# Causal attention scores of sixteen 8-wide heads, moved from the whole TensorE array to its two halves

## The chip, the cores and the metric

The kernel runs on one core of a Trainium2 chip. The metric is the device time of one execution in microseconds (us). A profiled execution also gives the span from its first to its last instruction.

## The reference

`x` is (8, 512, 128): eight sequences of 512 tokens. Four residual stages follow, each behind a layer norm:

```python
x = x + attn_a(layernorm(x))     # retention: r, k, v products, scan over time, rms norm, out product
x = x + ffn(layernorm(x))        # token mix, sigmoid(r) * (relu(k)^2 @ Wv)
x = x + attn_b(layernorm(x))     # 16 heads of width 8, causal, ALiBi
x = x + ffn(layernorm(x))        # the same weights again

# attn_b, per sequence (l = 512)
q, k, v = ...                                    # (16 heads, 512, 8) each, f32
scores = einsum('bhqd,bhkd->bhqk', q, k) / sqrt(8) - slope[h] * |pos_q - pos_k|, -inf where k > q
out = einsum('bhqk,bhkd->bhqd', softmax(scores), v)
out = out @ Wo.T + bo
```

## The kernel before

Everything is written for five engines by hand: PE (matmuls), ACT, DVE, POOL and SP (which issues the DMAs). Each engine runs its instructions in a fixed order and waits on semaphores. That order comes from tables: time is cut into iterations (one per sequence, b), each of four groups (g) of G = 4 heads, each of STEPS = 11 steps (k). In every step an engine emits what its table places there: the attention work through SLOT_STEP (an offset in steps from the start of a group) and the other stages through PE_STEP, ACT_STEP, DVE_STEP, POOL_STEP and SP_STEP (an offset from the start of a sequence, shifted by LEAD and DELAY_STEP). So the retention, ffn1, attention and ffn2 work of several sequences is laced between the head groups. A step is an order, not a time.

A head is only 8 wide. For accuracy q and k are split into three bf16 parts, and the six useful products of parts become 6 x 8 = 48 rows of a bf16 contraction (NSPLIT). More rows are put beside them: 12 of ALiBi bias (NBIAS), and, in 16-token stripes, 31 rows that push everything above the diagonal's stripe to -1e30, together 48 constant rows (NCONST). So `q_aug` and `k_aug` have 96 rows (MROW) for each of the 16 heads, and two more in the second pass (KROWS = 98). The split parts take a way through HBM: parts_to_dram (L494) writes them, parts_to_rows (L505) reads them back as rows of q_aug and k_aug.

For each group of four heads:

- **First pass** (`first_pass`, L1173): scores with queries on partitions, only to find the maximum of every query. Ten units (P1_UNITS), each filling one PSUM bank of 512 columns out of three (s1_bank); per unit one or two matmuls, then one matmul with an identity (`id_b`, 128 rows) that adds the causal mask to the diagonal blocks (L1183). DVE reduces each bank to maxima (`block_maxima`, L941 to L947, `group_maxima`, L953) and frees it.
- **Turn** (`turn_maxima`, L1188, at TURN_AT = 3): the negated maxima are transposed, cut into two bf16 parts by DVE (`copy_max_rows`, L963, L965) and written by two DMAs (`m_rows_in`, L483) into rows 96 and 97 of q_aug.
- **Second pass** (`second_pass`, L1203, from step 7): scores with keys on partitions, with the maximum already subtracted by those two rows. Eleven units (P2_UNITS) on two PSUM banks (s2_bank), no mask matmul. ACT takes the exponential of each (`exponentials`, L748) into `pt`.
- **Select** (`mask_diagonal`, L614): POOL zeroes what lies above the diagonal in the first 128 columns of each head's block of `pt`, four instructions per group.
- **Weigh** (`weigh_values`, L1219): f32 matmuls of `v_aug` (8 value columns and a column of ones, in a block of VW = 32) with `pt`; the four heads write the four 32-row strips of `o_bank`, so they use four 32-column strips of the array. Then ACT copies o_bank (`copy_o`, L754), PE turns it back into it (`turn_o`, L1226) and DVE divides by the sums (`normalise_o`, L970, L976).

The other PE work is in helpers: `to_channels` (L1079, one f32 matmul of 512 columns), `to_tokens` (L1084, four of 128), `turn` (L1069, four transposes), `turn_heads` (L1236), `sum_squares` (L1110) and `keep_busy` (L1075, filler matmuls of the KEEP_BUSY table, in the front and the tail only). Off PE, `mix` (L923) and `scan_state` (L886) are DVE's long instructions, and `residual_bias` (L597) one of POOL's. In the profile an f32 matmul shows as two entries, so four of them read x8.

## Time and profile before

| | before |
|---|---|
| time, median of 3 (lowest to highest) | 522.58 us (522.06 to 524.13) |
| time of the profiled execution | 524.08 us |
| its span | 522.3 us |
| PE busy | 471.6 us (90%) |
| PE weight loads busy | 295.6 us (57%) |
| DVE busy | 370.5 us (71%) |
| ACT busy | 294.0 us (56%) |
| POOL busy | 296.9 us (57%) |
| mean granted PE clock | 0.973 of 2.4 GHz |

Busy time is the union of an engine's instructions. Matmuls are pipelined, so their durations overlap: the distance between two starts, the pitch, says what one costs in a stream. A wait in the profile names the instruction that sat idle and the one that released it. The steady part runs from the first to the last turn of the maxima, 91 to 486 us.

### The profile page before, as it was taken

To read this page: it belongs to the slowest core of one execution; us is meant where nothing else is said; L and a number is where in the kernel's file an instruction comes from. 1 tells how busy PE (TensorE), PEld (TensorE's weight loads), DVE (VectorE), ACT (ScalarE), POOL (GpSimd) and SP (SyncE) were. 2 spreads that over 40 slices of the span, in tenths; PEclk is the share of its full clock that TensorE was granted. 3 is DMA by queue.
4 is the path that set the end of the run, shared out by engine and by line. 5 is a ranking of instruction groups with operands and counts; after the bars stand their busy time and mean duration, and the time that the engine had idled before them with its cause. 6 is when DMAs were issued, how large, how long until landed. Compare 5 with 4: busy or idle time off the path is not lost.

```text
span 522.3 us, 10070 instructions
## 1 busy us (share of the span) xinstructions
PE 471.6 (90%) x3646; PEld 295.6 (57%) x3646; DVE 370.5 (71%) x902; ACT 294.0 (56%) x542; POOL 296.9 (57%) x447
## 2 busy tenths in 40 slices
PE   7769788899999999899979998899989998999884
PEld 7658574464565555555555555555655554565454
DVE  7345418779699877888697959885888776879321
ACT  3112303467756676567656675567556775667821
POOL 3151754626778386847675667747693754327321
PEclk9879969899999999999999999999999998999999
DMA  8950162340216011610342032402150134000000
GB/s 177 141 81 19 48 197 60 93 114 2 60 30 176 3 53 31 172 33 3 82 126 78 3 82 61 123 3 75 34 158 3 52 93 121 2 9 16 16 8 20
DMA packets 30457, 34.67 MB, mean 66 GB/s; under 512 B 5892, under 2 KB 26756, under 8 KB 30212
## 3 DMA queue, kind: packets, MB, share of 16 engines
q1 hardware_dynamic: 29688, 33.51, 25.7%
q10 hardware_dynamic: 720, 0.53, 0.4%
q8 instruction: 29, 0.48, 0.4%
q14 instruction: 20, 0.16, 0.1%
HBM read 19.07 MB, written 14.68 MB: 65 GB/s over the span
## 4 chain that ended last, share of the span: by engine, by line
PE 51%; DVE 17%; POOL 16%; issue 8%; DMA 3%; ACT 3%; SPq 2%; POOLq 0%; DVEq 0%
PE o_bank L1219 10%; PE s_bank L1173 8%; PE s_bank L1203 8%; PE a_bank L1079 5%; POOL xn_ffn L414 4%; PE s_bank L1183 3%; PE c_bank L1079 3%; PE a_bank L1084 3%; PE c_bank L1084 2%; DVE xk_ffn L923 2%; POOL rstd_ffn L555 2%; DVE k_sb L886 2%; PE o_bank L1075 2%; DVE xr_ffn L923 2%; PE o_bank L1226 2%
## 5 line engine op out<-in xcount | busy, mean ns | idle before, releaser
L748 ACT ACTIVATE pt<-s_bank 128x512 f32<-128x512 f32 (+1 forms) x352 | 188.5, 559 | 91.0 <-PE s_bank L1203 90.1
L614 POOL TENSOR_SCALAR_AFFINE_SELECT pt<-pt 128x512 f32<-128x512 f32 x128 | 85.9, 679 | 121.3 <-ACT pt L748 121.1
L1173 PE MATMUL s_bank<-k_aug,q_aug 96*128 96x384 bf16 (+3 forms) x512 | 123.0, 302 | 14.8 <-DVE bmax L947 5.8
L1203 PE MATMUL s_bank<-q_aug,k_aug 98*128 98x256 bf16 (+3 forms) x512 | 126.8, 301 | 4.0 <-DMA q_aug<-m_rows 3.0
L947 DVE TENSOR_REDUCE bmax<-s_bank 128x4 f32<-128x512 f32 x128 | 83.0, 683 | 41.1 <-PE s_bank L1183 41.1
L941 DVE TENSOR_REDUCE negm<-s_bank 128x1 f32<-128x512 f32 x128 | 85.1, 681 | 21.8 <-PE s_bank L1183 21.8
L1173 PEld LDWEIGHTS s_bank<-k_aug,q_aug 96*128 96x128 bf16 x512 | 45.5, 98 | 78.7 <-issue 23.2
L1219 PE MATMUL o_bank<-pt,v_aug 128*32 128x512 f32 (+3 forms) x1024 | 89.6, 445 | 0.1
L1183 PE MATMUL s_bank<-mask_b,id_b 128*128 128x256 bf16 (+1 forms) x320 | 81.0, 253 | 0.0
L1203 PEld LDWEIGHTS s_bank<-q_aug,k_aug 98*128 98x128 bf16 x512 | 45.4, 98 | 39.1 <-ACT pt L748 7.8
L943 DVE TENSOR_REDUCE negm<-s_bank 128x2 f32<-128x512 f32 x64 | 42.0, 683 | 4.2 <-PE s_bank L1183 4.2
L1219 PEld LDWEIGHTS o_bank<-pt,v_aug 128*32 128x32 f32 x1024 | 23.5, 109 | 28.1 <-issue 17.0
L1075 PEld LDWEIGHTS o_bank<-ones_f 128*128 128x128 f32 x262 | 35.8, 220 | 3.1 <-issue 2.0
L1075 PE MATMUL o_bank<-ones_f 128*128 128x128 f32 x262 | 36.4, 303 | 1.1 <-POOL ones_f L540 1.1
L1183 PEld LDWEIGHTS s_bank<-mask_b,id_b 128*128 128x128 bf16 x320 | 31.2, 98 | 7.0 <-issue 2.7
L414 POOL TENSOR_SCALAR xn_ffn<-x,nmean_ffn,rstd_ffn 128x128 f32<-128x128 f32 x52 | 22.7, 447 | 1.6 <-PE c_bank L1069 0.3
L754 ACT ACTIVATE o_sb<-o_bank 128x512 f32<-128x512 f32 x32 | 19.2, 600 | 7.4 <-PE o_bank L1219 7.4
L923 DVE SCALAR_TENSOR_TENSOR xr_ffn<-dx_ffn,mu_sb,xnt_ffn 128x512 f32<-128x512 f32 x16 | 14.6, 913 | 11.5 <-POOL dx_ffn L579 11.5
L588 POOL TENSOR_TENSOR x<-dx_ffn,x 128x512 f32<-128x512 f32 x8 | 10.3, 1288 | 20.0 <-DVE dx_ffn L930 19.8
L1079 PE MATMUL a_bank<-xnt_retention,wa 128*128 128x512 f32 x38 | 20.1, 611 | 0.5 <-ACT k_sb L680 0.4
L579 POOL TENSOR_TENSOR dx_ffn<-xnt_ffn 128x512 f32<-128x512 f32 x16 | 16.3, 1032 | 7.0 <-ACT xnt_ffn L675 7.0
L1226 PE MATMUL o_bank<-id_f,o_sb 128*128 128x128 f32 x128 | 19.4, 273 | 1.0 <-ACT o_sb L754 1.0
(168 smaller groups left out, 722.1 us busy)
## 6 DMA issues: line engine op xcount, KB each, us to landing
q_dram<-qparts SPq DMA_DIRECT2D x48, 128.0 KB, 2.4
k_dram<-kparts SPq DMA_DIRECT2D x48, 128.0 KB, 2.4
q_aug<-q_dram SPq DMA_DIRECT2D x32, 192.0 KB, 3.3
k_aug<-k_dram SPq DMA_DIRECT2D x32, 192.0 KB, 3.9
x_in<-x SPq DMA_DIRECT2D x8, 256.0 KB, 4.4
out<-dx_ffn SPq DMA_DIRECT2D x8, 256.0 KB, 2.5
q_aug<-aug_q SPq DMA_DIRECT2D x2, 768.0 KB
k_aug<-aug_k SPq DMA_DIRECT2D x2, 768.0 KB
```

Source lines behind the costliest of these rows:

```text
L414: last = eng.tensor_scalar(xn[k][:, t, :], SRC[k][b % 2][:, t, :], nmean[k][:, t:t + 1], rstd[k][:, t:t + 1], ALU.add, ALU.mult)
L614: pool.affine_select(out=blk, in_=blk, compare_op=ALU.is_ge, fill=0.0, base=0, pattern=[[0, G], [1, P]], channel_multiplier=-1).then_inc(m ...
L748: act.activation(pt[s % 2][:, a:a + n], s2_bank[(g + i) % 2][:, 0:n], ACT.Exp).then_inc(exp_done, 1)
L941: dve.tensor_reduce(negm[nxt][:, h, 3:4], bank[:], AX.X, ALU.max, negate=True).then_inc(s1_free, 1)
L943: dve.tensor_reduce(negm[nxt][:, h:h + 2, 1:2].rearrange("p h o -> p (h o)"), bank[:].rearrange("p (h k) -> p h k", h=2), AX.X, ALU.max, n ...
L947: dve.tensor_reduce(bmax[nxt][:, h].rearrange("p a c -> p (a c)")[:, 2:], bank[:].rearrange("p (j k) -> p j k", j=NT), AX.X, ALU.max).then ...
L1075: pe.matmul(bank[:, 0:P], ones_f[:], ones_f[:], start=True, stop=True)
L1079: pe.matmul(bank[:], weight, src, start=True, stop=True).then_inc(signal, 1)
L1173: pe.matmul(bank[:, col:col + n], q_aug[p][0:MROW, head, q * P:(q + 1) * P], k_aug[p][0:MROW, head, 0:n], start=(col == 0), stop=False)
L1183: pe.matmul(diagonals, id_b[:], mask, start=False, stop=True).then_inc(s1_full, 1)
L1203: last = pe.matmul(s2_bank[(g + i) % 2][:, c * w:(c + 1) * w], k_aug[p][0:KROWS, G * g + h, j * P:(j + 1) * P], q_aug[p][0:KROWS, G * g + ...
L1219: last = pe.matmul(o_bank[VW * h:VW * (h + 1), j * P:T], v_aug[p][:, j, G * g + h, :], pt[s % 2][:, a:a + w], start=(j == 0), stop=(j == N ...
```

## The change

- **Operands on halves.** The 31 stripe rows go. An operand has 48 + 12 = 60 rows (NKEY) in the first pass and 62 (KROWS) in the second. Heads h = 0, 1 of a group lie in partitions 0 to 63, heads 2, 3 in 64 to 127 (`half_of`), so q_aug and k_aug hold two heads per slot and have 8 slots instead of 16.
- **Side by side.** A new function `scores` emits the matmuls of one first-pass unit and one second-pass unit in turns, then both masks. P1_UNITS and P2_UNITS are ordered so that in every step these two lie in different halves. Scores of steps k and k + 1 are emitted together in the even step.
- **Masks.** The causal mask is the product of two 64-row matrices (`mq_b`, `mk_b`, twice stacked), in the first pass as mq by mk, in the second as mk by mq. The second pass gets its own mask matmul in each unit; POOL's select is gone. The operands of the mask are 2^43 and 2^-43 against -2^82 and -2^-4.
- **Second-pass units.** Ten of 512 columns: the 384-column and the 128-column blocks of one head share a bank. PT_AT and PT_STEP move the blocks in `pt`, and the values are weighed in the order 0, 1, 3, 2.
- **Two groups in one o_bank.** A head's 8 value columns and ones column stand in columns 0 to 15 of its 32 for even groups and 16 to 31 for odd ones, the rest zero (`value_columns`); the odd group adds onto the even one. Copy, turn and normalise of o happen once per pair of groups (NP = 2 per sequence), on 8 heads. `head_of` says which heads a group holds.
- **DMAs.** The maxima rows take four DMAs per group instead of two, the operand rows four instead of two, each of two heads that are not neighbours in HBM. The constant rows loaded at the start are 12 and 14 per half instead of 48 and 50.
- **Tables.** STEPS is 12, TURN_AT 4; all step tables, delays and fillers are set anew. `attention_residual` also waits for the ffn2 result of the sequence before.

```diff
-P1_UNITS = [[(h, 3)] for h in range(G)] + [[(0, 1), (1, 1)], [(2, 1), (3, 1)]] + [[(h, 0), (h, 2)] for h in range(G)]
-P2_UNITS = [(0, [h]) for h in range(G)] + [(1, [h]) for h in range(G)] + [(2, [0, 1]), (2, [2, 3]), (3, [0, 1, 2, 3])]
+P1_UNITS = [[(0, 3)], [(2, 3)], [(1, 3)], [(3, 3)], [(0, 1), (1, 1)], [(2, 1), (3, 1)],
+            [(0, 0), (0, 2)], [(2, 0), (2, 2)], [(1, 0), (1, 2)], [(3, 0), (3, 2)]]
+
+P2_UNITS = [[(2, 0)], [(0, 0)], [(3, 0)], [(1, 0)],
+            [(2, 1), (2, 3)], [(0, 1), (0, 3)], [(3, 1), (3, 3)], [(1, 1), (1, 3)], [(2, 2), (3, 2)], [(0, 2), (1, 2)]]
...
-STEPS = 11
-TURN_AT = 3
+STEPS = 12
+TURN_AT = 4
+
+def unit_at(k):
+    if k < TURN_AT:
+        return k
+    return k - 2 if k >= TURN_AT + 2 else None
...
 SLOT_STEP = {
-    "second pass": 7,
-    "mask 0": 11,
-    "mask 1": 14,
-    "mask 2": 14,
-    "mask 3": 14,
-    "weigh values 0": 14,
-    "weigh values 1": 17,
-    "weigh values 2": 20,
-    "weigh values 3": 20,
-    "copy o": 20,
-    "turn o": 22,
-    "normalise o": 23,
+    "second pass": 10,
+    "weigh values 0": 17,
+    "weigh values 1": 19,
+    "weigh values 2": 21,
+    "weigh values 3": 21,
+    "copy o": 23,
+    "turn o": 25,
+    "normalise o": 25,
 }
...
 KEEP_BUSY = {
-    "retention k 0": 9,
+    "retention k 0": 5,
...
-    "first pass 0": 29,
+    "first pass 0": 26,
...
                 for r in range(2):
-                    sp.dma_start(dst[MROW + r:MROW + r + 1, G * g:G * g + G, :]
-                                 .rearrange("o h (i q) -> o (h i) q", q=P),
-                                 m_rows[p][r][:]).then_inc(m_loaded[p], 16)
+                    for u in range(2):
+                        row = HALF * u + NKEY + r
+                        sp.dma_start(dst[row:row + 1, 2 * g:2 * g + 2, :].rearrange("o h (i q) -> o (h i) q", q=P),
+                                     m_rows[p][r][2 * NT * u:2 * NT * (u + 1)]).then_inc(m_loaded[p], 16)
...
+            def first_pass(b, g, i, n):
...
+                h, q = P1_UNITS[i][n]
+                col, cols = sum(P * (before + 1) for _, before in P1_UNITS[i][:n]), P * (q + 1)
+                row, slot = half_of(h), slot_of(ng, h)
+                pe.matmul(s1_of(b, g, i)[:, col:col + cols], q_aug[p][row:row + NKEY, slot, q * P:(q + 1) * P],
+                          k_aug[p][row:row + NKEY, slot, 0:cols], start=(n == 0), stop=False)
+            def mask_first_pass(b, g, i):
+                h, q = P1_UNITS[i][0]
+                pe.matmul(diagonals(s1_of(b, g, i), P1_DIAGONALS[q]), mq_b[half_of(h):half_of(h) + HALF, :],
+                          mask_blocks(mk_b, h, P1_DIAGONALS[q]), start=False, stop=True).then_inc(s1_full, 1)
...
+            def scores(b, g, k):
+                unit = unit_at(k) if live(NG * b + g + 1) else None
+                passes = [(*slot, i) for i in range(N2) for slot in due(SLOT_STEP["second pass"] + i, b, g, k)]
+                for n in range(2):
+                    if unit is not None:
+                        first_pass(b, g, unit, n)
+                    for slot in passes:
+                        second_pass(*slot, n)
+                if unit is not None:
+                    mask_first_pass(b, g, unit)
+                for *_, i in passes:
+                    mask_second_pass(i)
...
                 for at, s, g, k in slots(b):
+                    if k % 2 == 0:
+                        scores(b, g, k)
+                        scores(b, g, k + 1)
+                    for n in range(NT):
+                        for slot in due(SLOT_STEP[f"weigh values {n}"], b, g, k):
+                            weigh_values(*slot, n)
+                    for slot in due(SLOT_STEP["turn o"], b, g, k):
+                        if slot[2] % 2:
+                            turn_o(*slot)
                     if k == TURN_AT and live(s):
                         turn_maxima(s, b, g)
```

## Rows read from the trace of the kernel before

**Rows 1.** Busy us (and count) of PE, PEld, DVE, ACT, POOL; clock, DMA share, GB/s.

```profile
91.00:486.00 395.00, 372.23 (x3002) 219.47 (x3002) 318.31 (x748) 257.28 (x481) 247.80 (x368) 0.99 0.23 62
```

**Rows 2.** The turn of the maxima: ns min/median/max, first and last start.

```profile
L1188 PE MATMUL s_bank<-id_f,negm x32: 269/272/274, 91.0 to 486.0; 128*16 128x128 f32 x32
```

**Rows 3.** Waits, the largest for PE: total us, times, longest us.

```profile
ACT pt L748 <- PE s_bank L1203: 90.1, 110, 2.9
```

**Rows 4.** Timeline of PE: start, us, instruction, and the idle time before it.

```profile
226.74 0.39 PE L1173 MATMUL s_bank<-k_aug,q_aug 96*128 96x128 bf16 x2 [0.82 <-DVE negm L943]
226.97 0.27 PE L1183 MATMUL s_bank<-mask_b,id_b 128*128 128x256 bf16 x1
227.09 0.38 PE L1203 MATMUL s_bank<-q_aug,k_aug 98*128 98x512 bf16 x1
227.39 0.86 PE L1219 MATMUL o_bank<-pt,v_aug 128*32 128x256 f32 x16
...
229.70 0.38 PE L1173 MATMUL s_bank<-k_aug,q_aug 96*128 96x512 bf16 x1
229.91 0.22 PE L1183 MATMUL s_bank<-mask_b,id_b 128*128 128x128 bf16 x1
229.97 0.33 PE L1203 MATMUL s_bank<-q_aug,k_aug 98*128 98x384 bf16 x1
```

**Rows 5.** Granted clock of PE in 40 slices of the span, in tenths.

```profile
PEclk9879969899999999999999999999999998999999
```

**Rows 6.** The chain that ended last, 455 to 486 us: start, us, what.

```profile
455.57 0.99 PE o_bank L1219 x8
...
457.17 0.86 PE c_bank L1079 x2
...
458.91 0.23 PE s_bank L1203 x4
459.14 0.78 PE o_bank L1219 x8
...
460.57 0.89 PE c_bank L1084 x8
...
462.56 0.79 PE o_bank L1219 x16
463.35 0.32 PE s_bank L1173 x2
...
475.18 0.44 PE o_bank L1226 x4
```

**Rows 7.** Groups of instructions: busy us, mean ns, idle before and its releaser.

```profile
L748 ACT ACTIVATE pt<-s_bank 128x512 f32<-128x512 f32 x224 | 130.3, 598 | 69.6 <-PE s_bank L1203 69.0
L614 POOL TENSOR_SCALAR_AFFINE_SELECT pt<-pt 128x512 f32<-128x512 f32 x128 | 85.9, 679 | 121.3 <-ACT pt L748 121.1
...
L748 ACT ACTIVATE pt<-s_bank 128x384 f32<-128x384 f32 x128 | 59.8, 490 | 21.4 <-PE s_bank L1203 21.0
...
L976 DVE TENSOR_TENSOR o_tm<-o_bank,rsum 128x128 f32<-128x128 f32 x32 | 9.3, 291 | 1.5 <-PE c_bank L1236 0.4
...
L963 DVE CAST m_rows<-s_bank 16x128 bf16<-16x128 f32 x32 | 8.7, 272 | 3.3 <-PE s_bank L1188 2.8
```

**Rows 8.** A mix and the scan on DVE: ns min/median/max, first and last start.

```profile
L923 DVE SCALAR_TENSOR_TENSOR xk_ffn<-dx_ffn,mu_sb,xnt_ffn x16: 743/747/1760, 35.0 to 512.8; 128x512 f32<-128x512 f32 x16
...
L886 DVE TENSOR_TENSOR_SCAN k_sb<-dcol,kvw x8: 1224/1647/1701, 19.2 to 370.3; 128x512 f32<-128x512 f32 x8
```

**Rows 9.** Issues of the maxima rows on SP: ns of one issue, min/median/max.

```profile
L483 SPq DMA_DIRECT2D q_aug<-m_rows x64: 502/576/1600, 92.2 to 487.5; - x64
```

**Rows 10.** The same DMAs: KB each, median us from issue to landing.

```profile
q_aug<-m_rows SPq DMA_DIRECT2D x64, 4.0 KB, 1.7
```

**Rows 11.** The chain that ended last, in the front: start, us, what.

```profile
13.55 2.01 PE o_bank L1075 x18
...
70.01 8.39 PE o_bank L1075 x58
```

More of the change, by code:

```diff
@@ L90, with head_of, slot_of, half_of @@
+def head_of(g, h):
+    return G * 2 * (g // 2) + 2 * h + g % 2
+def slot_of(g, h):
+    return 2 * g + h % 2
+def half_of(h):
+    return HALF * (h // 2)
+SLOT_STEP = {
+    "second pass": 10,
[6 more added lines that the diff above has]
+    "normalise o": 25,
 }
 SP_STEP = {
-    "parts q": 8,
-    "parts k": 16,
-    "operand rows 0": 19,
-    "operand rows 1": 29,
+    "parts q": 5,
+    "parts k": 14,
+    "operand rows 0": 17,
+    "operand rows 1": 18,
@@ L98 @@
     "operand rows 2": 24,
-    "operand rows 3": 22,
-    "load": 21,
+    "operand rows 3": 19,
+    "load": 38,
     "store": 48,
@@ L133 @@
 ACT_STEP = {
[L134 to L143 removed]
+    "copy turned retention": 6,
+    "copy k": 7,
+    "tanh r": 11,
+    "square u": 16,
+    "copy turned ffn1": 27,
+    "ffn tanh ffn1": 31,
+    "ffn relu ffn1": 35,
+    "square relu ffn1": 35,
+    "copy turned attention": 1,
+    "project q": 5,
     "project k": 8,
[L145 to L146 removed]
+    "copy v": 12,
+    "copy o t": 13,
     "copy turned ffn2": 23,
[L148 to L150 removed]
+    "ffn tanh ffn2": 29,
+    "ffn relu ffn2": 39,
+    "square relu ffn2": 41,
 }
 DVE_STEP = {
[L153 to L155 removed]
+    "normalise retention": -2,
+    "normalise ffn1": 21,
+    "normalise attention": -1,
     "normalise ffn2": 20,
[L157 to L167 removed]
+    "statistics retention": -13,
+    "scan state": 13,
+    "gate state": 14,
+    "mean square": 17,
+    "retention residual": 19,
+    "mix ffn1": 29,
+    "gate ffn ffn1": 37,
+    "statistics attention": -7,
+    "attention residual": 15,
+    "mix ffn2": 27,
+    "gate ffn ffn2": 43,
 }
@@ L315, in build @@
         bw_in, weights_in, aug_in = sem("bw_in"), sem("weights_in"), sem("aug_in")
-        fills, ones_set = sem("fills"), sem("ones_set")
+        fills, values_set = sem("fills"), [sem(f"values_set{p}") for p in range(2)]
         decay_steps, table_steps = sem("decay_steps"), sem("table_steps")
@@ L806, in _ @@
         def _(dve):
[L807 removed]
+            dve.memset(v_aug[0][:], 0.0).then_inc(values_set[0], 1)
+            dve.wait_ge(values_set[0], 1)
+            dve.memset(value_columns(0)[:, :, :, HD], 1.0).then_inc(values_set[0], 1)
             for p in range(2):
@@ L1189, in turn_maxima, with second_pass @@
                     .then_inc(s1_full, 1)
[L1191 to L1193 removed]
+            def second_pass(s, b, g, i, n):
+                blocks = P2_UNITS[i]
                 p = (s // NG) % 2
[L1195 to L1206 removed]
@@ new lines, in second_pass, with mask_second_pass @@
+                h, j = blocks[n]
+                col = sum(WIDTH[before] for _, before in blocks[:n])
+                row, slot = half_of(h), slot_of(g, h)
+                pe.matmul(s2_bank[i % 2][:, col:col + WIDTH[j]], k_aug[p][row:row + KROWS, slot, j * P:(j + 1) * P],
+                          q_aug[p][row:row + KROWS, slot, j * P:T], start=(n == 0), stop=False)
+            def mask_second_pass(i):
+                h, j = P2_UNITS[i][0]
+                pe.matmul(diagonals(s2_bank[i % 2], P2_DIAGONALS[j]), mk_b[half_of(h):half_of(h) + HALF, :],
+                          mask_blocks(mq_b, h, P2_DIAGONALS[j]), start=False, stop=True).then_inc(s2_full, 1)
@@ L1217, in weigh_values @@
                 for h in range(G):
-                    a = PT_AT[j] + w * h
-                    last = pe.matmul(o_bank[VW * h:VW * (h + 1), j * P:T], v_aug[p][:, j, G * g + h, :],
-                                     pt[s % 2][:, a:a + w], start=(j == 0), stop=(j == NT - 1))
+                    a = PT_AT[j] + PT_STEP[j] * h
+                    last = pe.matmul(o_bank[VW * h:VW * (h + 1), j * P:T], v_aug[p][:, j, head_of(g, h), :],
+                                     pt[s % 2][:, a:a + w], start=(n == 0 and g % 2 == 0),
+                                     stop=(n == NT - 1 and g % 2 == 1))
                 last.then_inc(pv_done, 1)
             def turn_o(s, b, g):
-                reach(pe, o_copied, b, g + 1, NG)
+                reach(pe, o_copied, b, g // 2 + 1, NP)
                 for t in range(NT):
```

334 lines of the change are left out of this document (146 added, 188 removed).

## The prediction

> **What bounds the kernel now.** I read the window over the steady part first [rows 1]. Between the first and the last turn of the maxima (one per group of four heads, 32 in all) lie 395.0 us [rows 2], so one group takes 395.0 / 31 = 12.74 us, and what the change can give must come from this period: before it lie 91 us of front, behind it 36 us of tail. In the same window PE is busy for 372.2 us (94%), DVE for 318.3, ACT for 257.3 and POOL for 247.8 [rows 1]: per group 12.0, 10.27, 8.30 and 7.99. Next, the waits: the longest sums are those of the other engines for PE, as ACT's for second-pass scores, 90.1 us in 110 pieces [rows 3], while PE is left with 23 us of idle time in 395. Last, the timeline and the chain of PE, which give the pitch (start to start) that a busy figure hides: a 512-column bf16 score takes 0.22 us, a mask of 128 or 256 columns 0.06 or 0.11 us, and scores of both passes follow each other without a hole [rows 4]. PE's order is the bound. The granted clock reads 9 tenths or more in nearly all slices behind the front [rows 5], 0.99 as a mean of the window [rows 1].
>
> PE's demand for one group, by pitches. Scores: each pass has ten banks' worth of 512 columns, 20 x 0.22 = 4.4. Masks of the first pass: 4 x 0.06 + 6 x 0.11 = 0.9. Weighing the values: 0.99 + 0.78 + 0.79 = 2.57 [rows 6]. Turn o, four transposes, 0.44 [rows 6]; turn maxima, one, 0.11. The rest comes per sequence: seven 512-column products of 0.86, seven four-block products of 0.89, five turns of 0.44 [rows 6] and about 0.4 for the square sums, 14.9, or 3.7 per group. Sum: 5.3 + 2.57 + 0.55 + 3.7 = 12.1 of 12.74; 5% is lost to waits and changes.
>
> **The change part by part.**
>
> *Scores on two halves.* The matmuls keep their columns and their number (16 per pass and group), but contract over 60 or 62 rows that lie in partitions 0 to 63 or 64 to 127, and neighbours in PE's order lie in different halves. Second-pass masks are added: 4 x 0.06 + 6 x 0.11 = 0.9. Laid end to end that is 5.3 + 0.9 = 6.2 us; perfectly side by side 3.1. No row shows two row halves at once. The nearest rows are the weighing, four heads on four strips of 32 columns: eight f32 passes of 512 columns take 0.99 us where two alone take 0.86 [rows 6], so strips do overlap, for 15% more. I take 3.1 x 1.1 = 3.4. Weight loads: four pairs of load and 128-column matmul go by in 0.23 us, 0.057 each [rows 6]; 52 loads per group are 3.0, so they don't set a higher bound than the columns.
> The Trainium skill (TensorE: Matmul & The Clock Gate, Measured speedup vs the span model) gives 3.07x for four row tiles instead of 4x; the same share for two tiles would make the scores some 4.0 us, as an estimate, and the period about 0.6 longer.
>
> *Changes of the array's shape.* PE now goes from halves to the whole array and back at every double step. The nearest price is the change between whole array and 32-column strips. Into it: the score at 227.09 should end its stream at 227.31, the weighing starts at 227.39, 0.08 later [rows 4]. Out of it: a 128- and a 384-column score take 0.33 where 0.22 is usual [rows 6], 0.11 more. There are six double steps per group; three have a weighing beside them, where changes existed, so I count six to eight new ones at about 0.09, 0.6 us. Bounds: 0 (a gain is excluded, a change can't save columns) and 12 x 0.16 = 1.9 (the whole tail of a matmul, 0.38 of duration less 0.22 of pitch [rows 4]).
> The Trainium skill says that a change of tiling mode drains TensorE (TensorEngine Tiling (Array Packing), Key Properties); by that rule this term exists, and the trace has it at 0.08 to 0.11 us.
>
> *Two groups in one o_bank.* The zeroed half of each 32-column value block lets the odd group add into the same bank. Weighing keeps its matmuls. Turn o is done for one group of two: 0.44 becomes 0.22 on PE. Copy o halves in number (512 columns, as an exponential, 0.598), and so does normalise o, whose multiplication of 0.291 [rows 7] gets twice as wide, and whose reciprocal costs about as much; DVE saves about 0.18 per group, ACT 0.30.
>
> *Second pass in ten banks instead of eleven.* All exponentials are 512 wide: ten of 0.598 for seven of 0.598 and four of 0.49 [rows 7]: 6.15 becomes 5.98.
>
> *No select on GpSimd.* Four per group, 679 ns each [rows 7]: POOL falls by 2.7, from 8.0 to 5.3. It isn't the bound, so directly this gives nothing, but one link less stands between exponential and weighing. One of DVE's mixes takes 743 ns at least and 1760 at most, the scan 1224 and 1701 [rows 8]; I read the upper values as work beside POOL's; a shorter POOL brings some of that back, 0 to 0.3 per group; I take 0.1.
>
> *Demand after.* PE 3.4 + 0.6 + 2.57 + 0.22 + 0.11 + 3.7 = 10.6. DVE 10.27 - 0.18 - 0.1 = 10.0: the ten reductions per group stay as they are. ACT 8.30 - 0.17 - 0.30 = 7.8. POOL 5.3.
>
> *Waits.* Before, the bound of 12.1 stood 15% above the next engine and the period came out 5% above it. Now PE and DVE lie close, and PE, which works in a fixed order, fills both s2 banks and two of three s1 banks in one double step. While DVE is away on a mix or a scan of up to 1.7 us [rows 8], reductions stand still, and PE waits for one already now, 0.82 us in one place [rows 4]; behind that wait stand the second pass, hence ACT. So I take 6% on 10.6: **11.25 us per group**.
>
> *The rows of the maxima.* m_rows_in issues four DMAs instead of two on SP, 0.576 each [rows 9], before the next second pass. Chain: turn 0.27 [rows 2], two copies 0.6 [rows 7], three issues 1.7, landing 1.7 [rows 9, 10], 4.3 us. PE does about five steps in between, 5 x 0.94 = 4.7. Covered by 0.4; without that cover it costs what it overruns, per group. SP's issues per sequence: 16 of these, 16 operand rows (eight before) and 12 parts, at 0.576 each 25 us of 45, so SP isn't a bound. What is queued behind m_rows_in are the parts and operand rows, placed steps ahead of their use. The operand rows move the same bytes in pieces of two heads with a step between, so 1 KB runs instead of 4; DMA is 23% busy [rows 1], so this is hidden; if it weren't, the cover is the steps between the operand rows (17 to 24) and their first pass (from 36 on).
>
> *Front and tail.* In front of the first pass stand 58 filler matmuls to 78.4 us [rows 11]; 26 x 2 instead of 29 x 2 at 0.147 give 0.9, and 5 fillers instead of 9 in front of the first k product up to 0.9 (the chain passes through them [rows 11]; the weights' copies come right behind, so I take 0.6). The constants of the operands shrink from 1.5 MB per buffer to 0.4; no compute engine waits for them in the rows, nothing. The tail, 36 us, is a chain of single steps that the change leaves; one exponential less, 0.6. The moved steps of the other stages: between -2 and +3, taken as zero. Front and tail: -2.1.
>
> *Sum.* (12.74 - 11.25) x 31 = 46.2. Span 522.3 - 46.2 - 2.1 = 474.0. The profiled execution took 524.08 around its span of 522.3, 1.5 above the median of 522.58, so the median lies 0.3 above the span: **474.3**.
>
> **The rivals.**
> *Overlap nearly free, DVE bounds.* If shape changes cost nothing, PE needs 10.0, equal to DVE, and with 4% of waits the period is 10.4: 522.3 - 72.5 - 2.1 + 0.3 = 448. For it: strips overlap well in the trace. Against: DVE's long pieces already stop PE.
> *Hand-over takes the place of the columns.* Both s2 banks are filled at once, and two exponentials (1.2 us) must end before the next pair; or the maxima rows arrive late by 0.5. Six waits of 0.15 per group on top: 12.1, so 522.3 - 19.8 - 2.1 + 0.3 = 501. For it: PE's other work between double steps is (10.6 - 4.0) / 6 = 1.1 us, just short of the pair. Against: the work is uneven only at some steps.
> *Every change drains in full.* 12 x 0.16 instead of 0.6 gives PE 11.9, period 12.6, time 516. The measured 0.08 to 0.11 speaks against it.
> *The halves don't run side by side.* Then the change adds 0.9 of masks and 0.6 of changes for nothing: PE 6.2 + 0.6 + 6.6 = 13.4, at the same 5% of loss 14.1, time 522.3 + 42 - 2 = 563; without the changes' price 544. The place is the score block of each double step; the point from which it decides is 12.04 - 6.6 - 0.6 = 4.8 us of scores per group: if less than a fifth of the 6.2 is hidden, the kernel is slower. For it: no row has two row halves, and all of today's scores go one after the other. Against: the strips. A variant without its own time: with less work in PE the granted clock falls to its lower level, 1.2 GHz, in stretches, as in the front, where PE waits for chains of single steps and slices read 6 or 7 tenths [rows 5]; at 10.6 of 11.25 PE stays as busy as now.
>
> **How the numbers follow.** Forecast (460 to 490) 0.50; DVE bounds (445 to 460) 0.17; hand-over (490 to 508) 0.18; full drains (508 to 519) 0.06; halves in series (over 525) 0.07; 0.02 for a time near today's. The range leaves out about 2 in 10: 449 to 504. A difference under 0.5%, 2.6 us, can't be told from none. Faster by more 0.90, within 0.03, slower 0.07.
>
> **What would show it.** In PE's timeline, two 512-column scores of different halves starting almost together: right for the overlap; pitches of 0.22 between them: wrong. The window between first and last turn of the maxima: 31 x 11.25 = 349 us, DVE busy near 310 of it, POOL near 165. In the waits, PE waiting for DVE's reductions and ACT's exponentials in larger pieces, hardly for m_rows. The first score after a change of shape starting about 0.1 late. First turn of the maxima near 88 us, tail near 35. The forecast falls if the maxima rows or ACT show up as PE's main wait, or if the granted clock reads below 0.95 in the middle.

## The result and the profile after

The changed kernel takes 495.39 us (median of four, 494.33 to 502.25) against 523.01 for the kernel before in the same comparison: a ratio of 0.946, 95% interval 0.943 to 0.950. The forecast was 474.3 with a range of 449 to 504. The sign and the range held; of the gain of 48 us some 28 came, and the time lies in the stretch of the hand-over rival (490 to 508), not in that of the forecast (460 to 490). One of the four executions, the one of 502.25, was in a slower state, and the ratio leaves it out. The profiled execution took 494.36 us with a span of 492.5.

The page's busy times and its row of granted clocks, for the kernel after:

```profile
PE 441.0 (90%) x3824; PEld 240.8 (49%) x3824; DVE 359.2 (73%) x871; ACT 269.1 (55%) x494; POOL 210.2 (43%) x320
...
PEclk9969898779999999999989998999999999999997
```

The steady part, as in [rows 1] and [rows 2]: busy times of PE, weight loads, DVE, ACT and POOL with counts, clock, DMA share and GB/s; then the turn of the maxima.

```profile
83.00:456.50 373.50, 352.12 (x3249) 175.04 (x3247) 308.32 (x717) 234.60 (x438) 164.55 (x247) 0.97 0.24 67
```

```profile
L1221 PE MATMUL s_bank<-id_f,negm x32: 273/277/382, 82.8 to 456.5; 128*16 128x128 f32 x32
```

Here the gain splits. The first turn comes at 82.8 instead of 91.0: 8.2 us in the front. From there to the last turn it is 373.7 instead of 395.0: 21.3 us, a period of 12.05 instead of 12.74. The tail is 36.0 instead of 36.3. DVE is at 308, POOL at 165 and ACT at 235, close to what was worked out (310, 165, 7.8 per group or 242). PE is still busy for 94% of the window, although it has less to do.

One double step in PE's timeline after (start, us, instruction), with the first-pass scores at L1209, the second-pass scores at L1240 and their masks at L1215 and L1246:

```profile
242.21 0.39 PE L1209 MATMUL s_bank<-k_aug,q_aug 60*128 60x512 bf16 x1
242.21 0.39 PE L1240 MATMUL s_bank<-q_aug,k_aug 62*128 62x512 bf16 x1
242.43 0.22 PE L1215 MATMUL s_bank<-mk_b,mq_b 64*128 64x128 bf16 x1
242.44 0.22 PE L1246 MATMUL s_bank<-mq_b,mk_b 64*128 64x128 bf16 x1
242.49 0.38 PE L1240 MATMUL s_bank<-q_aug,k_aug 62*128 62x512 bf16 x1
242.50 0.38 PE L1209 MATMUL s_bank<-k_aug,q_aug 60*128 60x512 bf16 x1
242.71 0.22 PE L1246 MATMUL s_bank<-mq_b,mk_b 64*128 64x128 bf16 x1
242.72 0.22 PE L1215 MATMUL s_bank<-mk_b,mq_b 64*128 64x128 bf16 x1
242.86 0.33 PE L1270 MATMUL o_bank<-id_f,o_sb 128*128 128x128 f32 x1
```

Two 512-column scores start in the same instant, and the next pair follows 0.28 us later (0.22 for the score, 0.06 for the mask). In [rows 4] one such score and its mask alone took that. The halves overlap without loss. The last pair of masks, started at 242.72, has streamed by 242.77; the transposes on the whole array start at 242.86, 0.09 later.

The waits after (waiting engine and line, releaser: total us, times, longest), as in [rows 3]. A wait of the weight load and one of its matmul often cover the same time, so the two are not added:

```profile
ACT pt L770 <- PE s_bank L1246: 100.9, 72, 5.0
...
PEld s_bank L1240 <- ACT pt L770: 30.7, 69, 1.0
...
PEld s_bank L1209 <- DVE bmax L972: 17.0, 38, 1.3
...
PEld s_bank L1209 <- DVE negm L968: 12.9, 18, 1.4
...
PEld s_bank L1240 <- DMA q_aug<-m_rows: 7.3, 10, 2.3
PE s_bank L1240 <- DMA q_aug<-m_rows: 5.8, 9, 2.2
```

ACT waits for PE, and PE's weight loads wait for ACT and DVE: a hand-over in both directions. For DVE's maxima that was so before as well (18.5 and 15.1 us on L941 and L943); for ACT it is new, as before PE's weight loads waited for it only this long:

```profile
PEld s_bank L1203 <- ACT pt L748: 7.8, 19, 0.8
```

To see where the group's 12.05 us go, I cut PE's timeline of the steady part into blocks of one kind: score blocks (L1209, L1215, L1240, L1246), weighing (L1262) and all the rest. A block lasts from its first matmul's start to the start of the next block's, so changes of shape and waits are in it. Sums over the part, divided by 31; the last columns are those of runs told below:

| us per group | before | after | undivided array | one step at a time | first pass first | second pass first |
|---|---|---|---|---|---|---|
| score blocks | 6.37 | 5.13 | 6.69 | 5.96 | 5.64 | 5.13 |
| weighing | 2.52 | 2.60 | 2.49 | 2.52 | 2.58 | 2.86 |
| the rest | 3.85 | 4.33 | 3.69 | 4.55 | 4.39 | 4.28 |
| sum | 12.74 | 12.06 | 12.87 | 13.03 | 12.61 | 12.27 |

The columns of the score blocks alone are 12288 / 2400 = 5.12 before and (12288 + 2048) / 2 / 2400 = 2.99 after. So 2.1 us came off the columns and only 1.24 off the blocks, and the rest, which has one turn of o less per pair of groups, grew by 0.48.

### The profile page after: what moved, and what is told of

Its sections match the earlier page's. It is cut to its first block and busy times, and to the rows that moved or that the text cites. A ratio compares the mean times of both kernels' runs of the same rounds, so it can differ in the third digit from the quotient of the medians.

```text
span 492.5 us, 10316 instructions
## 1 busy us (share of the span) xinstructions
PE 441.0 (90%) x3824; PEld 240.8 (49%) x3824; DVE 359.2 (73%) x871; ACT 269.1 (55%) x494; POOL 210.2 (43%) x320
## 5 line engine op out<-in xcount | busy, mean ns | idle before, releaser
L770 ACT ACTIVATE pt<-s_bank 128x512 f32<-128x512 f32 x320 | 176.1, 597 | 103.5 <-PE s_bank L1246 100.9
L1240 PE MATMUL s_bank<-q_aug,k_aug 62*128 62x384 bf16 (+3 forms) x512 | 108.4, 306 | 12.0 <-DMA q_aug<-m_rows 5.8
L1209 PE MATMUL s_bank<-k_aug,q_aug 60*128 60x384 bf16 (+3 forms) x512 | 106.8, 305 | 4.9 <-DMA k_aug<-k_dram 1.9
L972 DVE TENSOR_REDUCE bmax<-s_bank 128x4 f32<-128x512 f32 x128 | 81.2, 683 | 25.5 <-PE s_bank L1215 25.2
L1262 PE MATMUL o_bank<-pt,v_aug 128*32 128x512 f32 (+3 forms) x1024 | 90.8, 451 | 0.2 <-ACT pt L770 0.2
L1246 PE MATMUL s_bank<-mq_b,mk_b 64*128 64x256 bf16 (+1 forms) x320 | 74.6, 254 | 0.0
L1215 PE MATMUL s_bank<-mk_b,mq_b 64*128 64x256 bf16 (+1 forms) x320 | 72.4, 254 | 0.0
L1209 PEld LDWEIGHTS s_bank<-k_aug,q_aug 60*128 60x128 bf16 x512 | 35.1, 95 | 73.2 <-issue 21.5
L1240 PEld LDWEIGHTS s_bank<-q_aug,k_aug 62*128 62x128 bf16 x512 | 34.4, 95 | 44.8 <-ACT pt L770 30.7
L1262 PEld LDWEIGHTS o_bank<-pt,v_aug 128*32 128x32 f32 x1024 | 22.6, 110 | 23.1 <-issue 15.5
L1246 PEld LDWEIGHTS s_bank<-mq_b,mk_b 64*128 64x128 bf16 x320 | 28.7, 96 | 6.7 <-issue 0.7
L1215 PEld LDWEIGHTS s_bank<-mk_b,mq_b 64*128 64x128 bf16 x320 | 27.8, 96 | 0.4
L621 POOL TENSOR_TENSOR dx_ffn<-dx_ffn,x 128x512 f32<-128x512 f32 x8 | 10.1, 1265 | 36.4 <-DVE dx_ffn L955 36.4
```

The source lines that it names most:

```text
L621: pool.tensor_tensor(DST[k][p][:], gated[k][:].rearrange("p (t d) -> p t d", t=NT), SRC[k][p][:], ALU.add).then_inc(ffn_out[k], 1)
L770: act.activation(pt[s % 2][:, a:a + T], s2_bank[i % 2][:], ACT.Exp).then_inc(exp_done, 1)
L972: dve.tensor_reduce(bmax[nxt][:, h].rearrange("p a c -> p (a c)")[:, 2:], bank[:].rearrange("p (j k) -> p j k", j=NT), AX.X, ALU.max).then ...
L1209: pe.matmul(s1_of(b, g, i)[:, col:col + cols], q_aug[p][row:row + NKEY, slot, q * P:(q + 1) * P], k_aug[p][row:row + NKEY, slot, 0:cols], ...
L1215: pe.matmul(diagonals(s1_of(b, g, i), P1_DIAGONALS[q]), mq_b[half_of(h):half_of(h) + HALF, :], mask_blocks(mk_b, h, P1_DIAGONALS[q]), star ...
L1240: pe.matmul(s2_bank[i % 2][:, col:col + WIDTH[j]], k_aug[p][row:row + KROWS, slot, j * P:(j + 1) * P], q_aug[p][row:row + KROWS, slot, j * ...
```

## The experiments

All times stand beside runs of the kernel before on the same chip; as these move by up to 1 us, ratios are given too (the change: 0.946).

**No halves.** Theory: splitting the array costs time at each change of shape.

```diff
-                pe.matmul(s1_of(b, g, i)[:, col:col + cols], q_aug[p][row:row + NKEY, slot, q * P:(q + 1) * P],
-                          k_aug[p][row:row + NKEY, slot, 0:cols], start=(n == 0), stop=False)
+                pe.matmul(s1_of(b, g, i)[:, col:col + cols], q_aug[p][:, slot, q * P:(q + 1) * P],
+                          k_aug[p][:, slot, 0:cols], start=(n == 0), stop=False)
...
-                act.activation(pt[s % 2][:, a:a + T], s2_bank[i % 2][:], ACT.Exp).then_inc(exp_done, 1)
+                act.activation(pt[s % 2][:, a:a + T], s2_bank[i % 2][:], ACT.Exp, scale=1e-30).then_inc(exp_done, 1)
```

(The same in the second pass and in both masks; the constant rows are padded to 64 per half.)

> The changed kernel with score and mask matmuls contracting over all 128 rows, so that the array is never split in halves; matmuls, columns, waits and orders stay. Each score is then the sum of two heads, and the exponential is taken of almost zero, so attention's result is left out; the durations are of the same shapes. Theory (going from halves to the whole array and back costs some 0.24 us per double step): 0.5 to 1.0 us per group below the same-half kernel, that is 15 to 30 us faster than it. Rival (a change of shape costs nothing): equal to it within 5 us.

Measured: 521.47 us, ratio 0.998 (0.995 to 1.001), no faster than the kernel before. The window and the turn of the maxima of this run:

```profile
85.00:484.00 399.00, 391.93 (x3249) 228.81 (x3247) 310.75 (x717) 244.79 (x438) 164.46 (x247) 1.00 0.23 63
```

```profile
L1221 PE MATMUL s_bank<-id_f,negm x32: 272/273/273, 84.7 to 483.9; 128*16 128x128 f32 x32
```

The forecast was set against the run with partners in one half, told next, which did not do what it was built for: this one came out 10 us above it, where the theory had 15 to 30 below and the rival the same. Against the changed kernel it is the cleanest price of the halves, since all orders, semaphores and instruction counts stay: 26 us, 25.5 of them in the steady part (399.2 against 373.7). The clock doesn't stay: it is 1.00 here and 0.97 there, so at one clock the halves would be worth more than 26. It also shows what the change is without them: 4.2 us slower than before in the steady part and 6.3 faster up to the first turn (84.7 against 91.0). The pitches differ at the changes of shape. In the undivided kernel a pair of f32 products of 512 columns, up to the next score:

```profile
246.28 1.12 PE L1106 MATMUL c_bank<-xnt_attention,wb 128*128 128x512 f32 x2
247.24 0.38 PE L1209 MATMUL s_bank<-k_aug,q_aug 128*128 128x128 bf16 x2
```

and in the changed kernel:

```profile
236.21 1.13 PE L1106 MATMUL c_bank<-xnt_attention,wb 128*128 128x512 f32 x2
237.26 0.40 PE L1209 MATMUL s_bank<-k_aug,q_aug 60*128 60x128 bf16 x4
```

0.96 against 1.05. Both programs have the same matmuls in the same order, so every pitch can be laid beside its twin. At the full clock a change from work on the whole array into a score block costs 0.10 more in the halves. At the far side a mask of 128 columns is followed by a product on the whole array after 0.06 in the undivided kernel,

```profile
250.79 0.22 PE L1246 MATMUL s_bank<-mq_b,mk_b 128*128 128x128 bf16 x1
250.85 1.08 PE L1106 MATMUL a_bank<-xnt_retention,wa 128*128 128x512 f32 x2
```

and after 0.14 to 0.15 in the changed one, as at 242.72 above; the first product behind it is 0.05 (transposes) to 0.10 (512 columns) longer in pitch too. Between score blocks and the weighing, which uses strips in both kernels, the pitches are the same. Per group there are 3.1 changes in, 0.30 us, 3.7 changes out, 0.34, and 0.15 on the first products behind them: 0.8 us for changes of shape. What else "the rest" and the weighing are longer by, 0.3 us, lies in stretches at the lower clock (0.2) and in waits (0.1), and isn't a price of the shapes.

So of the 2.98 us that overlap takes off the columns (5.97 to 2.99), 0.8 go to changes of shape, 0.82 per group are left (25.5 us, the measured price), and 1.35 go to the lower clock and to waits that an undivided array had covered. The clock's part is bounded: 20.5 us of the changed kernel's steady part ran at 1.2 GHz and none of the undivided one's, so at most 10 us, 0.33 per group. At least 1.0 is left for waits; that figure is what remains after subtraction, not a sum of waits seen.

**Partners in one half.** The two units of a step were put in the same half.

```diff
-P2_UNITS = [[(2, 0)], [(0, 0)], [(3, 0)], [(1, 0)],
-            [(2, 1), (2, 3)], [(0, 1), (0, 3)], [(3, 1), (3, 3)], [(1, 1), (1, 3)], [(2, 2), (3, 2)], [(0, 2), (1, 2)]]
+P2_UNITS = [[(0, 0)], [(2, 0)], [(1, 0)], [(3, 0)],
+            [(0, 1), (0, 3)], [(2, 1), (2, 3)], [(1, 1), (1, 3)], [(3, 1), (3, 3)], [(0, 2), (1, 2)], [(2, 2), (3, 2)]]
```

> The changed kernel with the second-pass units swapped in pairs, so that the two units of a step lie in the same half; nothing else differs and the columns are the same. Theory (the halves overlap almost fully, and that is where the gain of the steady part comes from): the 14336 score and mask columns of a group go one after the other, 6.0 us instead of 3.0, less what hides in waits of about 1.4 us that PE has there now: 1.6 to 3.0 more per group, 545 to 590 us. Rival (PE's score time isn't what sets the period, DVE or ACT is): under 510.

Measured: 511.26 us, ratio 0.978. Neither forecast holds, because the experiment didn't do what I built it for. Its timeline:

```profile
250.20 0.40 PE L1209 MATMUL s_bank<-k_aug,q_aug 60*128 60x512 bf16 x2
250.43 0.39 PE L1240 MATMUL s_bank<-q_aug,k_aug 62*128 62x512 bf16 x2
250.65 0.23 PE L1215 MATMUL s_bank<-mk_b,mq_b 64*128 64x128 bf16 x2
250.71 0.23 PE L1246 MATMUL s_bank<-mq_b,mk_b 64*128 64x128 bf16 x2
250.87 0.66 PE L1270 MATMUL o_bank<-id_f,o_sb 128*128 128x128 f32 x4
```

In the program the second L1209 stands behind the L1240 and both masks of the first step. It starts with the first L1209 all the same: its half is free, and it passes three earlier matmuls that queue for the other half. The double step takes 0.67 us against 0.65. So the columns still lie side by side, and the 16 us are the price of the order alone: all second-pass scores start after the first-pass ones, ACT gets its banks later, and PE's second-pass weight loads wait 37.0 us for ACT instead of 30.7. That the later banks are what costs the 16 us is argued from these waits, not tested. The undivided array, above, had to stand in as the test.

**One step at a time.**

```diff
-                    if k % 2 == 0:
-                        scores(b, g, k)
-                        scores(b, g, k + 1)
+                    scores(b, g, k)
```

> The changed kernel with the scores of each step emitted in that step, no double steps. Theory (changes cost, and each double step is one in and one out): six more changes in and out at 0.24 and four units per group without a partner (0.28 each, less 0.14) are up to 2.0 per group more, and the waits for the banks of a double step, up to 1.4, fall away: 500 to 525 us. Rival (the waits of double steps, both s2 banks at once, are the main loss): 465 to 490.

Measured: 531.82 us, ratio 1.015 (1.011 to 1.019), slower than the kernel before and 7 above the theory's range; the rival is out by 40. Score blocks rise from 5.1 to 6.6 per group in number and from 5.13 to 5.96 in time, the rest by 0.22. The front is 5.2 us longer and the tail 4.7. The hand-over isn't eased either: PE's second-pass weight loads wait 32.7 us for ACT instead of 30.7. In one place of this run the second-pass score waits 0.48 us for its bank, and the mask of its partner, next in the program, stands behind it:

```profile
247.27 0.37 PE L1209 MATMUL s_bank<-k_aug,q_aug 60*128 60x512 bf16 x1
247.75 0.39 PE L1240 MATMUL s_bank<-q_aug,k_aug 62*128 62x512 bf16 x1
247.75 0.23 PE L1215 MATMUL s_bank<-mk_b,mq_b 64*128 64x128 bf16 x1
```

Without its double steps the change would have been a loss.

**The select on POOL.** The second pass's mask matmuls were taken out and `mask_diagonal` put back, at steps 14, 18, 20 and 18, with PE's weighing waiting for it. POOL's ffn2 residual had to move from step 39 to 43; a control has nothing but that move.

```diff
+            def mask_diagonal(s, b, g, j):
+                reach(pool, exp_done, b, N2 * g + EXPS_OF[j], NG * N2)
...
+                pool.affine_select(out=blk, in_=blk, compare_op=ALU.is_ge, fill=0.0, base=0,
+                                   pattern=[[0, G], [1, P]], channel_multiplier=-1).then_inc(masked, 1)
...
-                for *_, i in passes:
-                    mask_second_pass(i)
```

> The changed kernel without the mask matmuls of the second pass, and with the select on POOL before each weighing as before (POOL's ffn2 residual four steps later, so that the order has no circle). The exponential is taken of a sixteenth of the scores, as unmasked ones could overflow; attention's result isn't the reference's. Theory (the second pass's masks run beside the first pass's in the other half): taking them away saves 0.1 to 0.3 per group, the select gives some of it back: 487 to 500 us. Rival (they cost their columns, 0.9 per group): 465 to 475. Third (the select's removal was worth something of its own): over 502.

> The control of the select run: the changed kernel with nothing but POOL's ffn2 residual four steps later. If the moved step costs nothing, it is within 3 us of the changed kernel (494 to 497), and the 78 us of the select run belong to the select and its place in POOL's order. If it costs, it is over 500, and that much of the 78 is its own.

Measured: 573.42 us, ratio 1.097, for the select, 497.26, ratio 0.951 (0.947 to 0.956), for the control. The move costs 2 to 3 us at most, the select the other 76. Its waits:

```profile
POOL pt L652 <- ACT pt L785: 97.9, 42, 4.5
...
PEld o_bank L1280 <- POOL pt L652: 74.4, 39, 4.5
PE o_bank L1280 <- POOL pt L652: 63.5, 27, 4.2
POOL x L625 <- DVE dx_ffn L970: 43.6, 7, 7.4
POOL rrms L608 <- DVE msq L940: 43.3, 8, 7.3
```

POOL has time (51% busy), but in its fixed order the select stands behind instructions that wait for DVE, and PE's weighing behind the select. Before, each weighing came at least three steps after its select; here two of the four come one step after it. So this isn't the price of 128 selects, it is that of one engine more in the loop when the tables are set without it. A part of it is the clock: in this run it read lower all along,

```profile
PEclk8878987796989788896969779896969899899988
```

0.87 over the steady part (116 us of it at 1.2 GHz) against 0.97 (20.5 us), so up to 48 of the 76 us may be work at the lower clock. It is lowest where PE waited longest for the select (0.70 to 0.74 over the period between two turns). Waits and clock aren't separated. What the second pass's masks cost can be read from the 14 groups that ran at the full clock in both kernels: in 13 of them the score blocks are 0.26 to 0.51 us shorter without these masks, 0.4 in the mean, of 0.9 us of columns (in the last a wait makes them 1.3 longer). That is half their columns, as it should be if they run beside the first pass's; as waits differ too, the run doesn't prove it. It lies between theory (0.1 to 0.3) and rival (0.9).

I had credited a shorter POOL with some of DVE's long instructions. The scan, against 1224/1647/1701 in [rows 8], in the changed kernel and then in the select run:

```profile
L911 DVE TENSOR_TENSOR_SCAN k_sb<-dcol,kvw x8: 1224/1224/1226, 18.6 to 346.8; 128x512 f32<-128x512 f32 x8
```

```profile
L926 DVE TENSOR_TENSOR_SCAN k_sb<-dcol,kvw x8: 1224/1225/1225, 19.6 to 410.9; 128x512 f32<-128x512 f32 x8
```

It is short with the select back in place too, so the select wasn't what stretched it; the new tables put the scan beside other work.

**Half of the reductions' columns.**

```diff
-                    dve.tensor_reduce(negm[nxt][:, h, 3:4], bank[:], AX.X, ALU.max, negate=True).then_inc(s1_free, 1)
+                    dve.tensor_reduce(negm[nxt][:, h, 3:4], bank[:, 2 * P:], AX.X, ALU.max, negate=True).then_inc(s1_free, 1)
```

(and so in the other two forms)

> The changed kernel with each reduction of the first pass reading half of its columns (256 of 512; the maxima are then those of a part of the keys, and so what is subtracted before the exponential; the softmax divides it out again). Ten reductions of 0.68 us per group become some 0.41, so DVE's work falls by 2.7 us per group. Theory (what is left of the gain went into waits at the hand-over of banks, half of them for DVE: 45 us in 88 waits of the weight loads): up to 1.4 per group back, 455 to 480 us. Rival (PE's own columns and changes set the period, DVE's waits only fill holes that ACT would open anyway): 485 to 495.

Measured: 490.73 us, ratio 0.938 (0.935 to 0.940). The steady part of this run, where DVE is busy for 234 us instead of 308:

```profile
82.60:449.30 366.70, 345.57 (x3251) 172.20 (x3248) 234.09 (x716) 233.66 (x438) 164.35 (x247) 0.99 0.24 68
```

A quarter less work on DVE gives 4 to 5 us, 1%, and a part of that may be the clock's, as 10 us of this steady part were at the lower level against 20.5. The rival's range holds it. DVE isn't the bound of the changed kernel, though it is busy there for 83% of the window.

**Two DMAs for the maxima rows.**

```diff
-                for r in range(2):
-                    for u in range(2):
-                        row = HALF * u + NKEY + r
-                        sp.dma_start(dst[row:row + 1, 2 * g:2 * g + 2, :].rearrange("o h (i q) -> o (h i) q", q=P),
-                                     m_rows[p][r][2 * NT * u:2 * NT * (u + 1)]).then_inc(m_loaded[p], 16)
+                for r in range(2):
+                    row = NKEY + r
+                    sp.dma_start(dst[row:row + HALF + 1:HALF, 2 * g:2 * g + 2, :].rearrange("u h (i q) -> u (h i) q", q=P),
+                                 m_rows[p][r][:]).then_inc(m_loaded[p], 16)
```

> The changed kernel with the maxima rows written by two DMAs per group instead of four, each into both halves. SP's issue chain before the second pass falls by two issues, 1.1 us. In the changed kernel PE waits for these rows 13.1 us in 19 waits, before the change 7.7. Theory (the rows come late because of the two more issues): 484 to 491 us. Rival (the wait is taken over by ACT's or DVE's bank): 493 to 497.

Measured: 490.41 us, ratio 0.937 (0.935 to 0.940): the theory holds. The wait of PE's weight loads for these rows falls from 7.3 us to 0.3 (the 13.1 of the forecast adds the matmuls' waits, which cover the same time):

```profile
L512 SPq DMA_DIRECT2D q_aug<-m_rows x64: 495/496/605, 84.6 to 453.8; - x64
...
  PEld s_bank L1239: 0.3, 1
  PE s_bank L1239: 0.2, 1
```

Each of the four small issues took 0.632 us, each of the two takes 0.496: the chain in front of the second pass is 1.5 us shorter.

**The order within a double step.** Three orders with the same matmuls: both first-pass units first; both second-pass units first; and, on top of the two DMAs, the second-pass unit ahead of the first-pass one in each step. The first of them:

```diff
+                for n in range(2):
+                    for unit in units:
+                        first_pass(b, g, unit, n)
+                for unit in units:
+                    mask_first_pass(b, g, unit)
+                for n in range(2):
+                    for slots_of in passes:
+                        for slot in slots_of:
+                            second_pass(*slot, n)
```

> The changed kernel with another order within a double step: both first-pass units with their masks, then both second-pass units with theirs; the two of a kind lie in different halves, so the columns stay side by side. The second units wait for ACT 0.28 us later and DVE gets its banks earlier. Theory (the hand-over costs about 1 us per group, more than half of it ACT's exponentials, 35.7 us in 87 waits): 480 to 490 us. Rival (PE's order at a wait is what counts: a first-pass unit waiting for DVE now holds both second-pass units): 497 to 510.

> The changed kernel with both second-pass units of a double step and their masks ahead of both first-pass units, the opposite of the order that cost 21 us. Theory (what counts is how early ACT gets its banks; every exponential is a link of the chain that holds the next second-pass unit): 480 to 491 us. Rival (any order that puts two units of one kind together makes the second of them wait and holds all behind it): 500 to 515.

The third changes `scores` only in this:

```diff
                 for n in range(2):
+                    for slot in passes:
+                        second_pass(*slot, n)
                     if unit is not None:
                         first_pass(b, g, unit, n)
-                    for slot in passes:
-                        second_pass(*slot, n)
```

(and the masks accordingly)

> The kernel with two DMAs for the maxima rows, and within each step the second-pass unit ahead of the first-pass one, matmul by matmul; the double step keeps its order otherwise. Theory (ACT first): 484 to 489 us, a little under the two-DMA kernel's 490.4, since a unit that waits for DVE no longer holds the second pass of its own step. Rival (a unit that waits for ACT now holds DVE's): 492 to 500.

> Two DMAs for the maxima rows and both second-pass units ahead of both first-pass units. If the two effects add: the second-first kernel's time less 4.7 us; if both work on the same wait (before the first second-pass unit of a group), less than 2 us below the better of the two.

Measured: 516.24 us, ratio 0.987 (0.983 to 0.991), with the first pass first; 509.46, 0.974 (0.969 to 0.978), with the second pass first; 487.95, 0.935 (0.931 to 0.939), with the second-pass unit leading each step and two DMAs; 498.65, 0.952 (0.948 to 0.956), with two DMAs and the second pass first. What PE's second-pass weight loads wait for ACT, in the first two orders:

```profile
PEld s_bank L1240 <- ACT pt L770: 45.0, 92, 1.6
```

```profile
PEld s_bank L1240 <- ACT pt L770: 66.8, 121, 1.4
```

It was 30.7 in the changed kernel. The first order came out above even its rival's range (497 to 510). My theory "ACT's banks as early as possible" fell with the second. Its rival holds there (500 to 515), and in kind it fits both: put two units of a kind together and the second waits for the exponential of the unit just before, or for DVE's reduction, with everything behind it held, since PE's waits are taken in program order. Alternating the kinds keeps the partner at work meanwhile. The two effects of the fourth run don't add as forecast: the two DMAs take 11 us off the second-first order, not 4.7. There PE's weight loads had waited 19.3 us for the rows, 2.6 times as long as in the changed kernel.

The order that leads with the second pass, as its theory had it (484 to 489), is the fastest of all, 6 us below the changed kernel by the ratios (0.935 against 0.946) and below the kernel before by 34; against the two DMAs alone (0.937) its gain lies within the intervals.

**Fewer fillers in the kernel before.**

```diff
-    "first pass 0": 29,
+    "first pass 0": 14,
```

> The kernel before with 14 fillers instead of 29 ahead of the very first scores, 4.4 us less of them; nothing of the change is in it. The operand rows' DMAs are issued from 70.8 us on and take some 3 to 4 us, the fillers run to 78.4. Theory (of the 8.2 us that the change gained before the first turn of the maxima, some 3 are the fillers' overshoot): 518.5 to 521 us, the first scores at 74 to 76 us. Rival (the array runs at the lower clock after the shorter filling and gives it back): 522 to 526.

Measured: 523.09 us, ratio 1.001 (0.999 to 1.004). The scores did start earlier:

```profile
69.55 3.94 PE L1075 MATMUL o_bank<-ones_f 128*128 128x128 f32 x28
74.36 0.39 PE L1173 MATMUL s_bank<-k_aug,q_aug 96*128 96x512 bf16 x1 [0.87 <-DMA k_aug<-k_dram]
...
76.73 0.66 PE L1069 MATMUL c_bank<-id_f,xn_ffn 128*128 128x128 f32 x4 [0.69 <-POOL xn_ffn L414]
```

at 74.36 instead of 78.2, but the first turn of the maxima came at 92.4, later than 91.0: PE then waits for POOL's normalisation. The clock of this stretch (60 to 91 us) is 0.83 in both, so the rival doesn't explain it either, although the time lies in its range. The front's gain isn't in the fillers.

## Why the prediction held, and where it missed

- **Overlap of the halves.** Forecast 3.4 us of scores per group, 3.1 and a tenth more, as strips lose 15%; the pairs show no loss, 2.99, from 5.12 before. 2.1 off where 1.9 were forecast.
- **Changes of shape.** 0.6 forecast from prices of 0.08 and 0.11 at six to eight new changes. Measured against the undivided array: 6.8 new changes per group at 0.09 to 0.10, 0.64, and 0.15 on the first products behind them, 0.8 together. Count and price were right; the second place where a change out shows was not seen. The Trainium skill says that a change of tiling mode drains TensorE (TensorEngine Tiling (Array Packing), Key Properties); the traces agree, at 0.1 us a time. With the 0.16 of the rest and 0.03 of weighing, PE's demand fell by 2.13 - 0.8 + 0.19 = 1.5 per group, as forecast (12.1 - 10.6).
- **Both demands were set 0.6 too high.** I had spread the other stages of eight sequences over the 32 groups, 3.7 each. The blocks of the rest before, 3.85, less 0.55 for turns of o and maxima, are 3.3: a part of that work lies in front and tail. So before, 5.12 + 2.52 + 3.85 = 11.5 of demand stood under the 12.74, with 1.25 lost, not 0.64; after, 2.99 + 0.8 + 2.49 + 3.69 = 10.0 under 12.06, with 2.1 lost. As both are off alike, it did the difference no harm.
- **Waits.** The step that failed is "So I take 6% on 10.6": it let what is lost beside the demand stay as it was, 0.65 us, and it grew by 0.8. That is the whole of the 0.8 per group by which the period missed (12.05 for 11.25). At most 0.2 of it is the lower clock (below), the rest waits. The hand-over rival, given 0.18, had this period (12.1) and the mechanism, and by the prediction's own sign the forecast falls, as ACT is now PE's largest wait (30.7 us, 7.8 before). Of the rival's two parts the maxima rows cost 4 to 5 us in all (two DMAs), so my estimate that four issues are covered by 0.4 us was wrong: an issue took 0.632, not 0.576, and PE waited in 10 places, up to 2.3 us. The rest I put to the exchange of banks, more with ACT than with DVE: the waits for DVE's maxima had been there before, and a quarter less of DVE's work gave only 1%. That is argued; no run makes ACT faster. The runs reach a third of the growth, as the two DMAs and the second pass leading each step took 8.8 us off the steady part (373.7 to 364.9), of some 26. The sentence that DVE would bound beside PE was wrong.
- **Clock.** The variant named under the fourth rival happened in part. The mean of the window fell from 0.99 to 0.97, while the undivided kernel, with PE busy for 392 of 399 us, has 1.00. One such place in the changed kernel:

```profile
245.00:250.00 5.00, 4.85 (x48) 3.15 (x49) 4.93 (x10) 3.29 (x6) 0.00 (x0) 1.00 0.14 35
250.00:255.00 5.00, 4.41 (x33) 2.36 (x30) 4.03 (x18) 1.09 (x2) 3.48 (x7) 0.66 0.02 3
```

  It fell at 251.3, behind a place where PE had waited 0.59 us for DVE (L925). In all, 20.5 us of the steady part ran at 1.2 GHz instead of 2.4, 5.5%; if PE was at work through all of them, up to 10 us are lost, 7 more than before (6.8 us at the lower level). That is a bound, no measurement: of the 31 periods between turns the 26 at the full clock take 11.85 us in the mean, but the five others also hold other work.
- **Front and tail.** Forecast -2.1, measured -8.5, 8.2 of it in the front. The moved steps, taken as zero between -2 and +3, are the term that failed: without any halves the first turn already comes at 84.7, 6.3 us earlier. Which of the moved steps does it stays open; the one suspect that was tried, the fillers (in the kernel before), isn't it.
- **Sum.** Steady part -21.3 instead of -46.2, front and tail -8.5 instead of -2.1. The range held because it took in the hand-over case; the point forecast was too low by 21 us, or 4%. Luck had a part: the front gave 6.4 us that no term foresaw, and without them the time would have been some 502, just inside the 504.

## What to carry to other kernels

When a matmul stream is made shorter on an in-order engine, cost the two things that the long stream paid for without showing: every change of the array's shape (here 0.1 us in, 0.1 out and up to 0.1 on the first product behind, so bundle the divided work), and every bank that comes back from another engine at the pace of before. Emit units that wait for different engines in turns, not two of a kind in a row. And count small DMA issues in the chain ahead of a consumer one by one: 1.5 us less of them per group gave as much as taking a quarter of DVE's work away.

## What the hardware showed that I had not expected

- Two matmuls of 512 columns on the two halves of the array cost exactly what one costs, 0.22 us and no more, each with its own weight load of 0.095 us.
- A matmul whose half is free started together with one that stood four places ahead of it in the program, passing three for the other half. In this run the halves behave like two queues, so the pairing of neighbours needn't be exact. Where PE has to wait for another engine, this didn't help: the three orders that put two units of a kind together lost 14 to 21 us.
- Between the halves and the 32-column strips of the weighing a change cost nothing more than between the whole array and the strips.
- The undivided array, busy for 98% of its steady part, held the full clock throughout; the changed kernel, busy for 94%, fell to the lower level for 5.5% of it, the select run, busy for 81%, for a quarter. The kernel before was busy for 94% too and lost only 1.7%, so the share alone doesn't tell.
